# Three edge layers of a graph network rewritten: one outer product for four combines, an order of its own for each layer, and the store of new rows on ScalarE's queue

### Which function is being tuned?

```python
def _L1_gnn_ref(x, node_attr, edge_scalars, edge_attr_sh, edge_src, edge_dst, ...):
    ...
    h = jax.nn.silu(edge_scalars @ (Wfc1 / jnp.sqrt(jnp.float32(FC_IN))))
    w = h @ (Wfc2 / jnp.sqrt(jnp.float32(FC_H)))
    ...
    f0 = x0 @ Wl1_0 * a * inv8
    f1 = jnp.einsum('num,uv->nvm', x1, Wl1_1) * a[..., None] * inv32
    e0 = f0[edge_src]
    e1 = f1[edge_src]
    sh0 = edge_attr_sh[:, :1]
    sh1 = edge_attr_sh[:, 1:4]
    mid0 = w0 * e0 * sh0
    mid1 = w3 * jnp.einsum('eum,em->eu', e1, sh1) / jnp.sqrt(3.0)
    mid2 = w1[:, :, None] * e0[:, :, None] * sh1[:, None, :]
    mid3 = w2[:, :, None] * e1 * sh0[:, :, None]
    ...
    n0, n1 = (smean(mid0), smean(mid1))          # means over the edges of a target
    n2, n3 = (smean(mid2), smean(mid3))
    scal = jnp.concatenate([n0, n1], axis=1)
    vec = jnp.concatenate([n2, n3], axis=1)
    alpha = scal @ Wa * a * inv96
    out_s = scal @ Wl2_s * a * inv96
    out_v = jnp.einsum('num,uv->nvm', vec, Wl2_v) * a[..., None] * inv96
    conv = jnp.concatenate([out_s, out_v.reshape(n, 3 * MUL1)], axis=1)
    return sc + alpha * conv

x = _layernorm(x + _L0_gnn_ref(...)); x = _layernorm(x + _L1_gnn_ref(...)); ...
```

### What was edited?

The four combine steps on VectorE, which multiply a bank by one component of the edge's vector each, become two: an outer product over both banks of a lane with a copy, and one multiply-add for each tile. The two banks of a lane are one buffer, the vector input is multiplied by the edge's vector ahead of the message product (a new step, on VectorE in the first layer and on GpSimd in the others, from data loaded in a turned layout by one more DMA), and the last message weights are 65 columns wide. The product of a row with its own weights moves from the sums to the messages. The twelve fill products of a tile go. Each layer has an order and a period of its own. The step that keeps the numbers of a tile is split in two, and the store of new rows is begun by ScalarE's queue in the first two layers.

```diff
@@ -891,9 +891,9 @@
+    w["msg_a"] = sb(f"edge{l}_msg_a", [128, U + 1 + VS])
     w["msg_c"] = sb(f"edge{l}_msg_c", [V, V])
-    w["msg_d"] = sb(f"edge{l}_msg_d", [V, 3 * (1 + S)])
+    w["msg_d"] = sb(f"edge{l}_msg_d", [V, 1 + S])
 
     with nc.Block() as block:
...
+            v.tensor_scalar(w["msg_d"][:, 1:1 + S], r_sv[:, :], fan * 3 ** -0.5, None, ALU.mult)
             if wa is not None:
-                v.tensor_scalar(w["msg_a"][0:S, 0:1], r_wa[:, :], fan, None, ALU.mult)
+                v.tensor_scalar(w["msg_a"][0:S, U:U + 1], r_wa[:, :], fan, None, ALU.mult)
+                v.tensor_scalar(w["msg_d"][:, 0:1], r_wav[:, :], fan * 3 ** -0.5, None, ALU.mult)
             for c in range(3):
-                m = w["mod3"][:, c:c + 1]
-                v.tensor_scalar(w["msg_c"][:, :].rearrange("p (w c) -> p c w", c=3)[:, c, :], r_vv[:, :], m, fan,
-                                ALU.mult, ALU.mult)
-                o = c * (1 + S)
-                v.tensor_scalar(w["msg_d"][:, o + 1:o + 1 + S], r_sv[:, :], m, fan * 3 ** -0.5, ALU.mult, ALU.mult)
-                if wa is not None:
-                    v.tensor_scalar(w["msg_d"][:, o:o + 1], r_wav[:, :], m, fan * 3 ** -0.5, ALU.mult, ALU.mult)
+                v.tensor_scalar(w["msg_c"][:, :].rearrange("p (w c) -> p c w", c=3)[:, c, :], r_vv[:, :],
+                                w["mod3"][:, c:c + 1], fan, ALU.mult, ALU.mult)
     return basis, hid
 
 
@@ -1030,6 +1027,9 @@
             ("dst_row", [P, LANES, W], I32),
             ("first", [P, LANES], F32),
             ("y", [P, T, 4], F32),
+            ("ys", [V, LANES, W], F32),
+            ("fv_y", [V, LANES, W], F32),
+            ("attr_now", [P, LANES, J], F32),
             ("attrs", [P, T, 64], F32),
             ("root", [P, LANES, 2, J], F32),
             ("root_a", [P, LANES, 2, J], F32),
-def edges_layer(nc, sem, sb, banks, inp, w, e, index, tables, ordered, l, nodes, edges):
+def edges_layer(nc, sem, sb, banks, pairs, inp, w, e, index, tables, ordered, l, nodes, edges):
...
+    OWN, FILL = 320, 0
...
+    y_t = inp["edge_attr_4_t"]
...
+    part = (8.60, 8.60, 8.30)[l]
+    order = [
+             [("load", 1.61), ("turn_attr", 1.89), ("load_dst", 3.37), ("keep_attr", 3.38), ("mask", 4.82),
+              ("normalize", 7.54), ("turn_src", 8.38), ("copy_attr", 10.15), ("hidden1", 10.24), ("copy_src", 11.08),
+              ("turn_dst", 12.28), ("activate1", 12.35), ("copy_dst", 12.56), ("hidden2", 12.91),
+              ("activate2", 14.81), ("gather_next", 16.57), ("linear", 16.6), ("copy_linear", 18.88),
+              ("weights", 19.53), ("along", 19.54), ("products", 20.73), ("keep_into", 21.23), ("messages", 25.0),
+              ("add_self", 25.77), ("outer", 25.97), ("combine", 26.78), ("add_up", 31.5), ("copy_sums", 32.8),
+              ("half_factor", 33.08), ("whole_factor", 33.63), ("add_messages", 34.99), ("measure", 36.54),
+              ("merge", 37.0), ("widen", 38.27), ("scatter", 43.22), ("store_new", 43.73)],
+             [("load_dst", 1.03), ("roots", 1.09), ("keep_attr", 3.55), ("load", 4.54), ("root_attr", 5.48),
+              ("turn_attr", 6.01), ("mask", 6.08), ("copy_attr", 7.57), ("normalize", 7.79), ("turn_src", 9.22),
+              ("copy_src", 10.76), ("turn_dst", 11.15), ("hidden1", 11.46), ("copy_dst", 13.32),
+              ("activate1", 13.46), ("linear", 13.86), ("gather_next", 14.13), ("copy_linear", 14.9),
+              ("keep_into", 17.41), ("along", 18.06), ("weights", 18.17), ("products", 19.28), ("messages", 21.99),
+              ("outer", 25.05), ("add_self", 25.65), ("combine", 26.2), ("add_up", 27.91), ("copy_sums", 29.52),
+              ("limit_count", 30.31), ("invert", 31.13), ("part_attr", 31.66), ("half_factor", 33.51),
+              ("whole_factor", 33.67), ("add_messages", 35.12), ("measure", 35.99), ("merge", 38.77),
+              ("widen", 39.06), ("store_new", 41.87), ("scatter", 42.91)],
+             [("load", 0.09), ("load_dst", 7.07), ("keep_attr", 9.04), ("roots", 13.37), ("root_attr", 15.2),
+              ("mask", 15.38), ("normalize", 17.03), ("turn_src", 17.12), ("turn_attr", 17.76), ("copy_src", 18.64),
+              ("copy_attr", 19.65), ("turn_dst", 19.74), ("copy_dst", 20.07), ("hidden1", 20.48), ("linear", 22.26),
+              ("activate1", 23.64), ("copy_linear", 24.84), ("along", 25.55), ("weights", 26.32),
+              ("gather_next", 27.72), ("keep_into", 28.07), ("products", 29.5), ("messages", 31.94), ("outer", 34.2),
+              ("add_self", 35.27), ("combine", 35.4), ("add_up", 37.33), ("copy_sums", 37.76),
+              ("whole_factor", 40.45), ("add_messages", 42.0), ("measure", 42.82), ("merge", 46.0), ("widen", 47.46),
+              ("scatter", 55.15)]][l]
+
...
+    along = "pool" if l else "dve"
+    done[along]["along"] = "along"
...
+                   **{e_: [done[e_][step] for step, begin in order if step in done[e_]] for e_ in done})
...
@@ -1132,6 +1154,17 @@
 
     func, scale = [(ACT.Gelu_apprx_tanh, 8 ** -0.5), (ACT.Silu, 0.25), (ACT.Relu, 10 ** -0.5)][l]
 
+    def along_y(eng, n, i):
+
+        eng.wait_ge(t["act"][n], count_at(t, i + 1, "act", "linear_copied"))
+        if l:
+            gate(eng, t)
+        eng.wait_ge(attrs_loaded[n], 64 * i + 64)
+        if l:
+            gate(eng, t)
+        eng.tensor_tensor(e["fv_y"][:, n, :], e["fv"][:, n, :], e["ys"][:, n, :], ALU.mult
+                          ).then_inc(t[along][n], 1)
+
     with nc.Block() as block:
         @block.sync
         def _(sp):
...
                 own = slice(J * n, J * n + J)
                 sp.dma_start(e["attrs"][:, own, 0:basis], attrs[:, bass.ds(i * T + J * n, J), :]
                              ).then_inc(attrs_loaded[n], 16)
                 sp.dma_start(e["y"][:, own, :], y_view[:, bass.ds(i * T + J * n, J), :]
...
+                sp.dma_start(e["ys"][:, n, :], y_t[:, bass.ds(i * ROWS + W * n, W)].unsqueeze(0).broadcast_to([U, 3, W])
+                             ).then_inc(attrs_loaded[n], 16)
                 sp.dma_start(e["dst_row"][:, n, :],
                              inp["dst"][bass.ds(i * ROWS + W * n, W)].unsqueeze(0).broadcast_to([P, W])
                              ).then_inc(attrs_loaded[n], 16)
...
-            def store_new(n, i):
-                sp.wait_ge(t["dve"][n], count_at(t, i + 1, "dve", "widened"))
-                gate(sp, t)
-                sp.dma_start(ordered_view[l + 1][:, bass.ds(i * T + J * n, J), :], e["new"][:, n, :, :]
-                             ).then_inc(new_stored[n], 16)
-
...
             run_rounds(sp, rounds, order, part, dict(load=load, **(dict(load_dst=load_dst) if l else {}),
-                                                     **(dict(store_new=store_new) if l < 2 else {})))
+                                                     ))
...
             def scatter(n, i):
 
-                p.wait_ge(t["act"][n], count_at(t, i + 1, "act", "attr_kept"))
+                p.wait_ge(t["act"][n], count_at(t, i + 1, "act", "into_kept"))
                 gate(p, t)
...
-            run_rounds(p, rounds, order, part, dict(**(dict(roots=roots) if l else {}), gather_next=gather_next,
-                                                    scatter=scatter))
+            by_layer = dict(roots=roots, along=lambda n, i: along_y(p, n, i)) if l else {}
+            run_rounds(p, rounds, order, part, dict(**by_layer, gather_next=gather_next, scatter=scatter))
...
             def products(n, i):
                 a, b = banks[2 * n], banks[2 * n + 1]
                 v.wait_ge(t["pe"][n], count_at(t, i + 1, "pe", "weights"))
+                v.wait_ge(t[along][n], count_at(t, i + 1, along, "along"))
                 v.tensor_tensor(e["p01"][:, n, :], a[:, 0:W], e["f01"][:, n, :], ALU.mult)
                 v.tensor_tensor(e["p2"][:, n, :], b[0:V, 0:W], e["fv"][:, n, :], ALU.mult)
-                one(v.tensor_tensor(e["p3"][:, n, :], b[0:V, W:2 * W], e["fv"][:, n, :], ALU.mult), n)
-
-            def combine(k):
-
-
-                def step(n, i):
-                    if k:
-                        after(i, n, f"combined{k - 1}")
-                    else:
-                        v.wait_ge(t["pe"][n], count_at(t, i + 1, "pe", "messages"))
-                    for j in range(J):
-                        bank, y = banks[2 * n + j], e["y"][:, J * n + j, k:k + 1]
-                        scalars, vectors = e["msg"][:, n, j, 0:1 + S], e["msg"][:, n, j, 1 + VS:1 + X]
-                        if k == 0:
-                            v.tensor_scalar(scalars, bank[0:P, 0:1 + S], y, None, ALU.mult)
-                            ins = v.tensor_scalar(vectors, bank[0:P, 97:193], y, None, ALU.mult)
-                        else:
-                            o = 193 + (k - 1) * (1 + S)
-                            v.scalar_tensor_tensor(scalars, bank[0:P, o:o + 1 + S], y, scalars, ALU.mult, ALU.add)
```

(152 more changed lines are left out.)

7 lines of the change are left out of this document (3 added, 4 removed).

### What did one profiled run look like?

The page is one execution under the profiler, slowest core; times in us unless marked ns, Lnnn a source line. Parts: engine busy times, 40 slices in busy tenths (PEclk is TensorE's granted clock), DMA queues, the critical chain, the costliest instruction groups (busy, mean ns, idle before and its releaser), DMA issues. The chain is left out here.

```text
span 9229.7 us, 233025 instructions
## 1 busy us (share of the span) xinstructions
PE 7975.6 (86%) x55923; PEld 7281.8 (79%) x55923; DVE 7893.8 (86%) x39248; ACT 4512.2 (49%) x17307; POOL 5351.4 (58%) x6708
## 2 busy tenths in 40 slices
PE   7999999999998999978888688885788788783998
PEld 7999999999997888867666577774777777773998
DVE  7999999999997888868888688885888888887998
ACT  5888888888886333323322233331222222221554
POOL 4666666666666777755555455554444444441777
PEclk9999999999998999989999899997888888886999
DMA  3444444444443333322222222221111111111222
GB/s 96 141 139 141 139 141 138 140 139 141 137 141 106 76 77 77 77 61 68 68 68 68 58 58 57 57 57 37 39 39 39 40 40 39 39 40 39 82 82 68
DMA packets 1015944, 758.92 MB, mean 82 GB/s; under 512 B 459290, under 2 KB 975598, under 8 KB 1015168
## 3 DMA queue, kind: packets, MB, share of 16 engines
q1 hardware_dynamic: 737920, 458.36, 18.7%
q0 software_dynamic: 164352, 162.20, 7.2%
q10 hardware_dynamic: 112896, 130.11, 3.9%
HBM read 362.07 MB, written 393.72 MB: 82 GB/s over the span
## 5 line engine op out<-in xcount | busy, mean ns | idle before, releaser
L751 ACT ACTIVATE nodes_x<-nodes_z 128x161 f32<-128x161 f32 x2352 | 983.7, 422 | 288.3 <-DVE nodes_z L675 286.0
L134 PE MATMUL bank<-ident 128*128 128x128 f32 x6800 | 1046.8, 306 | 59.0 <-PEq L898 59.0
L134 PEld LDWEIGHTS bank<-ident 128*128 128x128 f32 x6800 | 1010.1, 221 | 103.9 <-issue 59.5
L1218 POOL DMA_INDIRECT table<-edge_new,edge_into_now x600 | 732.5, 1221 | 565.5 <-issue 514.3
L829 PE MATMUL bank<-self_v,nodes_v_t 128*128 128x98 f32 x4704 | 980.0, 290 | 0.0
L1186 POOL DMA_INDIRECT edge_rows<-table,edge_ends_now x416 | 519.6, 1249 | 598.2 <-DVE edge_carry L1071 532.4
L827 PE MATMUL bank<-self_s,nodes_s_t 128*128 128x65 f32 x4704 | 838.2, 260 | 4.9 <-ACT nodes_v_t L741 3.5
L675 DVE SCALAR_TENSOR_TENSOR nodes_z<-bank,nodes_z 128x162 f32<-128x162 f32 x2352 | 795.9, 379 | 48.9 <-PE bank L829 38.2
L827 PEld LDWEIGHTS bank<-self_s,nodes_s_t 128*128 128x128 f32 x4704 | 747.7, 193 | 40.2 <-issue 12.7
L1452 ACT ACTIVATE edge_sums<-bank 125x163 f32<-125x163 f32 x600 | 151.1, 304 | 1284.1 <-PE bank L1540 1284.1
L829 PEld LDWEIGHTS bank<-self_v,nodes_v_t 128*128 128x128 f32 x4704 | 719.5, 193 | 0.0
(11 more groups left out here) (498 smaller groups left out, 29621.3 us busy)
## 6 DMA issues: line engine op xcount, KB each, us to landing
table<-nodes_z SPq DMA_DIRECT2D x784, 164.0 KB, 1.8
nodes_z<-rows SPq DMA_DIRECT2D x392, 164.0 KB, 2.7
table<-nodes_z ACTq DMA_DIRECT2D x392, 164.0 KB, 2.8
out<-nodes_res ACTq DMA_DIRECT2D x392, 160.0 KB, 1.8
nodes_v_t<-x_t SPq DMA_DIRECT2D x392, 96.0 KB, 2.1
edge_dst_row<-dst SPq DMA_DIRECT2D x300, 122.1 KB
ordered<-edge_new SPq DMA_DIRECT2D x200, 160.2 KB
edge_rows<-ordered SPq DMA_DIRECT2D x200, 160.2 KB
```

Source lines behind the costliest of these rows:

```text
L134: pe.matmul(banks[2 * ((n + lead) % LANES) + odd][:, 0:128], w["ident"][:, :], w["ident"][:, :], start=True, stop=True)
L751: ins = act.activation(x3[:, k, :], z[:, l + 1, k, 0:X], ACT.Square, bias=z[:, l + 1, k, MEAN:MEAN + 1], scale=-1.0, accum_out=total[:, l, ...
L1218: p.indirect_dma_start(target, bass.IndirectOffsetOnAxis(ap=e["into_now"][:, k:k + 1], axis=0), e["new"][:, n, j, :], None, bounds_check=n ...
```

### How fast was the old version?

| what | value |
|---|---|
| time, median of 3 runs | 9245.86 us (9240.2 to 9255.14) |
| the profiled execution's own time | 9231.65 us |
| its span | 9229.7 us |
| TensorE matmuls busy | 7975.6 us (86%) |
| VectorE busy | 7893.8 us (86%) |
| GpSimd busy | 5351.4 us (58%) |
| ScalarE busy | 4512.2 us (49%) |
| L1303, VectorE, all three layers | 509.6 us, 283 ns each |
| L1305, VectorE, all three layers | 453.4 us, 252 ns each |

### What was expected?

It took TensorE (8.5 us a tile with gaps) and GpSimd (8.4) as the floor; 8.7 us a tile plus 40 to 45 us a layer gave about 2745 us, 610 less than 3355: 8640 us, between 8500 and 8800.

### Did it help?

The edit saved 7.0% of the run time.

The changed kernel takes 8601.01 us (8595.86 to 8609.7, 3 runs) beside 9245.86 us: ratio 0.9303, 95% interval 0.9282 to 0.9324.

A forecast was written before the change was run, and what follows sets the result against it.

The forecast's parts named there:

- waits set the rate of the second and third layers: Second and third edge layers: in-order engines waiting on each other set the rate, about 12.1 and 11.1 us a tile.
- the new order should hide the waits: Edge layers: steps of a lane spread across more of a round, so waits should hide; 8.7 us a tile taken.
- TensorE bounds the first layer, at 944.7 busy of 1032 us: First edge layer before the change: TensorE busy 944.7 of 1032 us, VectorE 878.0.
- The sum of a tile, 8.7 us in every layer: All three edge layers, 100 lane tiles each: 8.7 us a tile after the change, above a floor of about 8.5.
- the 40 to 45 us of start and drain: Each edge layer: 40 to 45 us added to the tiles' time, for about 2745 us in all three.
- GpSimd's term: First layer, a tile: four gathers and two scatters, 7.3 us, plus about 1.1 us of issue gaps, 8.4 us.
- 7.6 us of work and 0.9 us of gaps: TensorE, a tile: 9.4 less 1.8 leaves 7.6 us; with the first layer's 0.9 us of gaps, 8.5.
- VectorE's relief: VectorE: four combines of about 4.4 us go, cheaper steps replace them; it falls by some 2.6 to 3 us a tile.
- The way in which it could have been slower, ScalarE held at each store: Slower case, chance 0.04: ScalarE's held stores and the longer order cost 0.6 us more a tile than before, 9425 us.

### Why was the prediction right, and where its parts were off?

**The main cause is the new order of the steps, and it is worth its full size only because work went at the same time.** With the rewritten steps, no fills and the store on ScalarE's queue, the old order takes 1.0085 of the time before and the new one 0.9303, a difference of 7.8%, some 720 us. The lower clock that the old order then has (0.80 in the second and third layers) may be part of that. With 24 fill products a tile in both, at a clock of 0.98 in both, it is 1.0228 against 0.9796, 4.3%. The rewritten steps in the old order gain nothing, with the store on ScalarE's queue or on SyncE's (1.0085 and 1.0108). Given the new order, the work counts: 24 fill products a tile put back, twice those of the kernel before, cost 455 us, and ten multiply-adds a tile put back on VectorE (2.0 us of its busy time) cost 300 us. The new order with the four old combines was not run, so what it brings without the removed work is not shown.

**That waits set the rate of the second and third layers was right.** The prediction said that neither TensorE nor VectorE fills those layers and that the new order should hide the waits. Before, VectorE waited 164 us for GpSimd's roots in the second layer and TensorE 156 us for the combined messages; after, 12 and 2 us. That layer fell from 1211 to 845 us. The old order with the same steps leaves it at 1281 us: the wait for the combined messages goes there too, but VectorE waits 332.5 us for the roots, and TensorE 161.6 us for the rows that VectorE normalizes behind them.

**That TensorE bounds the first layer, at 944.7 busy of 1032 us, was wrong.** The busy time held fills that sat in gaps. With the fills left out of the kernel before, and nothing else, that layer stays at 1066 us with its set-up. It fell to 975 us in the change. In the old order, with the rewritten steps and no fills, it takes 991 us with the store on ScalarE's queue and 1012 with it on SyncE's: of the 91 us, the rewritten steps brought 54, the store's queue 21 and the order the last 16. Which of the rewritten steps did it was not tried alone.

**The sum of a tile, 8.7 us in every layer, was off in each, and the errors cancelled.** Measured, with the 40 to 45 us of start and drain taken off, are about 9.3, 8.0 and 8.9 us. That the total came within 39 us is luck in that part.

- First layer: GpSimd's term was 8.4 us, from four gathers, two scatters and 1.1 us of gaps that the profile called issue. The gap behind each indirect DMA is 0.30 us whatever the profile names as its end, so it is six times 0.30, 1.8 us, and the floor 9.1 us, or 9.3 at the mean of 1.25 us that the DMAs took after the change. The prediction had counted only the gaps of one name; the others were hidden in waits for VectorE.
- Second layer: TensorE was given 7.6 us of work and 0.9 us of gaps. The work was right (773.27 us in 100 tiles); the gaps nearly vanish in the new order. GpSimd is level with it: two gathers, two scatters, the roots and the new product come round every 7.97 us (from 4399.44 to 4407.41 us, for one).
- Third layer: ScalarE waits for the target rows that SyncE loads, 241.4 us in all, 31.9 of them at the start. That load stands behind the four loads of edge data in SyncE's queue, and SyncE waits 564.6 us for VectorE's combined messages before those. No run moved that load, so that it sets this layer's rate is argued, not shown. The waits of the changed kernel, 4788 to 5725 us, the second row from SyncE's own list:

```profile
engine line waited for: us in total, times, longest us
ACT edge_key_now L1443 <- DMA edge_rows<-ordered: 241.4, 59, 31.9
...
SPq L57 <- DVE edge_msg L1330: 564.6, 96, 10.3
```

**VectorE's relief was mis-sized.** Forecast were 2.6 to 3 us a tile; its busy time fell from 893 to 660, from 963 to 758 and from 898 to 696 us, 2.0 to 2.3 us a tile. The replaced instructions were priced rightly: in the second layer their mean durations add up to 4.39 us a tile before and 1.36 after, 3.0 less. But others there take longer than before (below), an estimated 0.9 us a tile from their means before and after: the last addition 532 ns instead of 385, the largest mask 635 instead of 344. It cost little, as GpSimd and TensorE are as full.

**The way in which it could have been slower, ScalarE held at each store, did not come.** It is the other way round: with the store back on SyncE's queue the kernel takes 0.9517 instead of 0.9303, 131 us of it in the first layer, because there the store, waiting for widened rows, holds the loads behind it. The Trainium skill, Perfetto Trace Analysis, section "DMA Optimizations", says that in loops it may pay to give one DMA-capable engine the loads and another the stores. The 2.1% agree with it; in the old order the same move brought 21 us (0.2%), so the gain depends on the order of the steps.

What stays open: the old order was tried with one placing of the new steps, near the old ones; another placing may do better.

### What carries over to other kernels?

Ask of a busy engine what its work waits for before adding up its instructions: if it is idle behind other in-order engines, removing its work may bring nothing until the order lets the steps of several tiles overlap. Filler that looks costly may be free there (leaving it out of the kernel before changed the time by 0.4%), and is no longer so in a dense order. Change the order and the work together, and find the floor of each stage by counting an instruction with the gap that always follows it. A store that waits for late results should not stand on a queue ahead of loads that are needed early.

### What did the runs show of the hardware that was not expected?

**Some VectorE instructions stretch beside indirect DMAs.** The last addition of a tile reads two operands from the on-chip buffer. In the changed kernel's second layer it has a median of 374 ns and a longest of 843 (4200 to 4500 us):

```profile
engine op xcount: duration ns min/median/max, first and last start us, forms
L1387 DVE SCALAR_TENSOR_TENSOR edge_new<-edge_sums,edge_factor,edge_new x75: 367/374/843, 4199.5 to 4493.9; 125x161 f32<-125x161 f32 x75
```

and two of them in a row in the timeline:

```profile
start us, us, engine line op out<-in xcount [idle before <-releaser]
4414.13 1.21 POOL L1247 DMA_INDIRECT table<-edge_new,edge_into_now  x1 [0.30 <-ACT edge_new L1462]
...
4414.23 1.12 DVE L1387 SCALAR_TENSOR_TENSOR edge_new<-edge_sums,edge_factor,edge_new 125x161 f32<-125x161 f32 x2
...
4421.88 0.67 DVE L1387 SCALAR_TENSOR_TENSOR edge_new<-edge_sums,edge_factor,edge_new 125x161 f32<-125x161 f32 x2
...
4422.04 1.30 POOL L1247 DMA_INDIRECT table<-edge_new,edge_into_now  x1 [0.30 <-ACT edge_new L1462]
```

Where the DMA instruction was first, the pair took 1.12 us and ended with it (4415.35 and 4415.34 us); where the pair was first, it took 0.67. L1379, an addition of the same shape with one operand from a bank, has 372 ns in that stretch. Running beside a DMA instruction is not enough: counted over the whole second layer, the 56 such additions that began 0.3 to 0.5 us into a scatter (L1247) took about 835 ns, and the 94 that began within its first 0.2 us about 372; in the first layer 19 that began 0.3 to 0.5 us into one took about 377. The Trainium skill, SBUF — State Buffer, section "SBUF: two separate sides", says that VectorE and GpSimd share a pair of ports as an exclusive lock, for a VectorE instruction with two operands from that buffer against a GpSimd one that reads it, and that the later one is fully blocked. The additions that ended with the DMA agree; those that ran through beside it in 372 and 377 ns do not. What decides between them stays open; no run here took the DMAs away.

**The granted clock follows the gaps.** With the rewritten steps in the old order and no fills, TensorE waits up to 4.0 us ahead of a turn in the second layer, and the clock granted over the layer is 0.80. The same two matmuls of 250 columns then take 1.04 us in part of the stretch, where the granted clock is 0.50, the lower level of 1.2 GHz (first row, 4607 to 4609 us), instead of 0.59 in the changed kernel, where it is 1.00, the level of 2.4 GHz (second row, 4403 to 4406 us):

```profile
start us, us, engine line op out<-in xcount [idle before <-releaser]
4607.88 1.04 PE L1546 MATMUL bank<-edge_v_t,lin_v 96*96 96x250 f32 x2
...
4404.18 0.59 PE L1558 MATMUL bank<-edge_v_t,lin_v 96*96 96x250 f32 x2
```

With 24 fill products a tile in that order the clock is 0.98, and the layer takes 1223 instead of 1281 us. What the clock alone gave back cannot be read from this, as the fills take time too. With the kernel before, leaving its 12 fill products a tile out took the second layer from 0.98 to 0.88 and from 1211 to 1242 us. In the first layer of the changed kernel it is 0.89 with TensorE busy 867 of 975 us, and costs nothing there as far as the runs show, since GpSimd sets the rate: VectorE's work put back left that layer at 977 us with the clock at 0.97.
